# Which engine copies the transposed probabilities out of PSUM in the first and last attention

## The diff under test

Where `parted` is true, VectorE copies both banks of the even step of a pair and ScalarE both banks of the odd step. The semaphores now belong to the bank and not to the engine, and the wait for the last `pv` of the old probabilities is made in the first two steps of a half phase. The copies' number, size and places stay.

```diff
--- before.py
+++ after.py
@@ -72,6 +72,12 @@
         if given:
             self.projections = [("Q", 0), ("V", 1)]
         self.schedule = fills
+
+    def banks_of(self, engine, s):
+
+        if self.parted:
+            return (0, 1) if (s % 2 == 0) == (engine == "dve") else ()
+        return (0,) if engine == "act" else (1,)
 
     def fills(self, kind):
 
@@ -452,8 +458,7 @@
                 dve_chain = shared("att_dve_chain")
                 prob_ready = shared("att_prob_ready")
                 tr_ready = shared("att_tr_ready")
-                evac_act = shared("att_evac_act")
-                evac_dve = shared("att_evac_dve")
+                evacuated = [shared(f"att_evacuated{i}") for i in range(2)]
                 fill_ready = shared("att_fill_ready")
                 fill_taken = shared("att_fill_taken")
                 pv_ready = shared("att_pv_ready")
@@ -656,8 +661,8 @@
 
                     def pv_waits(ph, hf):
 
-                        pe.wait_ge(evac_act, count(ph, steps, half * (hf + 1)))
-                        pe.wait_ge(evac_dve, count(ph, steps, half * (hf + 1)))
+                        pe.wait_ge(evacuated[0], count(ph, steps, half * (hf + 1)))
+                        pe.wait_ge(evacuated[1], count(ph, steps, half * (hf + 1)))
                         if att.given and hf == 0:
                             pe.wait_ge(v_loaded, count(ph, 16, 16))
                         if not (ph[0] == "first" and hf == 0):
@@ -671,7 +676,7 @@
                         pe.wait_ge(prob_ready, count(ph, steps, s + 1))
                         for i in range(2):
                             if not (ph[0] == "first" and s == 0):
-                                pe.wait_ge(evac_dve if i else evac_act, count(ph, steps, s))
+                                pe.wait_ge(evacuated[i], count(ph, steps, s))
                             for j in range(4):
                                 kt = 4 * i + j
                                 last = nc.tensor.transpose(TR[i][:, j * P:(j + 1) * P],
@@ -873,11 +878,12 @@
 
                     def evacuate(ph, s):
                         hf, h, q = s // half, s % nh, s // nh % 2
-                        act.wait_ge(tr_ready, count(ph, 2 * steps, 2 * s + 1))
-                        if s % half == 0 and ph[0] != "first":
-                            act.wait_ge(pv_ready, count(ph, 2, hf - 1))
-                        nc.scalar.copy(probT[:, hf, h, 0:4, q * P:(q + 1) * P],
-                                       TR[0][:, :].rearrange("p (k q) -> p k q", q=P)).then_inc(evac_act, 1)
+                        for i in att.banks_of("act", s):
+                            act.wait_ge(tr_ready, count(ph, 2 * steps, 2 * s + i + 1))
+                            if s % half < 2 and ph[0] != "first":
+                                act.wait_ge(pv_ready, count(ph, 2, hf - 1))
+                            nc.scalar.copy(probT[:, hf, h, 4 * i:4 * i + 4, q * P:(q + 1) * P],
+                                           TR[i][:, :].rearrange("p (k q) -> p k q", q=P)).then_inc(evacuated[i], 1)
 
                     def high_parts(dst, src, lo, hi):
                         for kt in range(KT):
@@ -1091,11 +1097,13 @@
 
                     def evacuate(ph, s):
                         hf, h, q = s // half, s % nh, s // nh % 2
-                        dve.wait_ge(tr_ready, count(ph, 2 * steps, 2 * s + 2))
-                        if s % half == 0 and ph[0] != "first":
-                            dve.wait_ge(pv_ready, count(ph, 2, hf - 1))
-                        nc.vector.tensor_copy(probT[:, hf, h, 4:8, q * P:(q + 1) * P],
-                                              TR[1][:, :].rearrange("p (k q) -> p k q", q=P)).then_inc(evac_dve, 1)
+                        for i in att.banks_of("dve", s):
+                            dve.wait_ge(tr_ready, count(ph, 2 * steps, 2 * s + i + 1))
+                            if s % half < 2 and ph[0] != "first":
+                                dve.wait_ge(pv_ready, count(ph, 2, hf - 1))
+                            nc.vector.tensor_copy(probT[:, hf, h, 4 * i:4 * i + 4, q * P:(q + 1) * P],
+                                                  TR[i][:, :].rearrange("p (k q) -> p k q", q=P)
+                                                  ).then_inc(evacuated[i], 1)
 
                     def low_parts(done, parts, src, lo, hi):
                         for kt in range(KT):
```

## The computation

```python
Q = split_heads(queries @ Wq.T + bq)      # queries = layernorm(x)
K = split_heads(keys @ Wk.T + bk)         # keys = values = ctx_1024
V = split_heads(values @ Wv.T + bv)
e = jnp.einsum('bhmd,bhnd->bhmn', Q, K)
a = jax.nn.softmax(e, axis=-1)
O = jnp.einsum('bhmn,bhnd->bhmd', a, V)
O = O.transpose(0, 2, 1, 3).reshape(O.shape[0], O.shape[2], H * DH)
return O @ Wo.T + bo
```

## Where the time went without the edit

| | before |
|---|---|
| time, median of 3 | 2501.14 us (2500.92 to 2503.81) |
| profiled execution: its own time | 2498.89 us |
| profiled execution: span | 2497.0 us |
| TensorE busy (PE) | 2099.4 us, 84% |
| VectorE busy (DVE) | 1277.9 us, 51% |
| ScalarE busy (ACT) | 973.6 us, 39% |
| mean granted TensorE clock | 0.925 |

### Its profile

How to read it: one execution, slowest core, us unless ns; L and a number is a source line. 1 busy time by engine, 2 the same in 40 slices (tenths; PEclk the granted TensorE clock), 3 DMA queues, 4 the chain that set the end, 5 groups by cost and what they waited for, 6 DMA issues and landing times. The chain is left out here.

```text
span 2497.0 us, 41038 instructions
## 1 busy us (share of the span) xinstructions
PE 2099.4 (84%) x14394; PEld 1591.9 (64%) x14395; DVE 1277.9 (51%) x2357; ACT 973.6 (39%) x1760; POOL 320.2 (13%) x360
## 2 busy tenths in 40 slices
PE   5999999998897796589999855489999995888964
PEld 3777777776786365455666544366677663688964
DVE  4556556563223345477777751366766664421111
ACT  3555455452333113256656611155555553111100
POOL 1111111112102000001000001211211112200002
PEclk9999999998999898799999967699999997899987
DMA  2400000004425200000000003201111101402232
GB/s 67 126 10 9 9 9 9 9 10 151 153 88 161 94 1 3 29 9 1 10 9 0 3 1 121 75 26 36 32 34 32 44 23 47 160 23 92 89 120 66
DMA packets 80802, 124.37 MB, mean 50 GB/s; under 512 B 10794, under 2 KB 62002, under 8 KB 77234
## 3 DMA queue, kind: packets, MB, share of 16 engines
q1 hardware_dynamic: 63832, 100.34, 12.2%
q10 hardware_dynamic: 13056, 12.59, 1.5%
q0 software_dynamic: 3840, 10.49, 1.3%
HBM read 91.27 MB, written 32.11 MB: 49 GB/s over the span
## 5 line engine op out<-in xcount | busy, mean ns | idle before, releaser
L677 PE MATMUL psum<-ident,L_prob 128*128 128x128 f32 x3136 | 422.2, 278 | 51.0 <-ACT L_probT L879 49.7
L677 PEld LDWEIGHTS psum<-ident,L_prob 128*128 128x128 f32 x3136 | 349.0, 142 | 163.6 <-ACT L_prob L818 83.0
L818 ACT ACTIVATE L_prob<-psum,L_negmax 128x1024 f32<-128x1024 f32 x256 | 285.5, 1116 | 340.9 <-DVE L_negmax L947 340.9
L1097 DVE COPY L_probT<-psum 128x512 f32<-128x512 f32 x392 | 270.6, 690 | 205.6 <-PE psum L677 205.1
L947 DVE TENSOR_REDUCE L_negmax<-psum 128x1 f32<-128x1024 f32 x256 | 301.5, 1219 | 122.9 <-PE psum L636 122.9
L651 PE MATMUL psum<-L_probT,L_V 128*64 128x256 f32 (+2 forms) x3200 | 351.1, 389 | 10.5 <-ACT L_probT L879 6.0
L636 PE MATMUL psum<-L_K,L_Q 64*128 64x512 f32 (+1 forms) x2048 | 295.6, 417 | 14.9 <-ACT L_prob L818 7.8
L651 PEld LDWEIGHTS psum<-L_probT,L_V 128*64 128x64 f32 (+2 forms) x3200 | 192.6, 131 | 151.3 <-issue 73.5
L879 ACT COPY L_probT<-psum 128x512 f32<-128x512 f32 x392 | 226.0, 577 | 138.2 <-PE psum L677 138.2
L636 PEld LDWEIGHTS psum<-L_K,L_Q 64*128 64x128 f32 (+1 forms) x2048 | 181.6, 188 | 78.4 <-issue 30.0
L818 ACT ACTIVATE L_prob<-L_prob,L_negmax 128x1024 f32<-128x1024 f32 x128 | 147.1, 1149 | 156.3 <-DVE L_negmax L967 153.6
(11 more groups left out here) (333 smaller groups left out, 2675.4 us busy)
## 6 DMA issues: line engine op xcount, KB each, us to landing
L3f_up_sb<-in_L3f_up SPq DMA_DIRECT2D x8, 1888.0 KB
k_ahead<-ahead_stage ACTq DMA_DIRECT2D x32, 256.0 KB, 5.4
L0f_up_sb<-in_L0f_up SPq DMA_DIRECT2D x8, 1024.0 KB
L_k_raw<-k_ahead SPq DMA_DIRECT2D x16, 512.0 KB, 3.3
L3f_down_sb<-in_L3f_down SPq DMA_DIRECT2D x8, 944.0 KB
v_ahead<-ahead_stage ACTq DMA_DIRECT2D x16, 256.0 KB, 4.0
L_mraw<-in_L_mask SPq DMA_DIRECT2D x2, 2048.0 KB, 10.3
L_V<-v_ahead SPq DMA_DIRECT2D x16, 256.0 KB, 2.6
```

The source lines that it names most:

```text
L677: last = nc.tensor.transpose(TR[i][:, j * P:(j + 1) * P], prob[:, s % att.probs, kt * P:(kt + 1) * P], ident[:])
L818: nc.scalar.activation(prob[:, s % att.probs, :], src, ACT.Exp, bias=negmax[:, s:s + 1], accum_out=sums[:, s:s + 1]).then_inc(prob_ready, 1)
L1097: nc.vector.tensor_copy(probT[:, hf, h, 4:8, q * P:(q + 1) * P], TR[1][:, :].rearrange("p (k q) -> p k q", q=P)).then_inc(evac_dve, 1)
```

## Forecast, written ahead of the run

TensorE was taken to bound both attentions; 11 us from output-projection pairs and 4 us ahead of probabilities times values, all in the last attention, sum to 15 us, nothing elsewhere, giving 2486 us, range 2479 to 2496.

## Measured

New time over old: 0.9875, so faster.

| | before | after |
|---|---|---|
| time, median of 6 | 2500.43 us (2491.85 to 2503.81) | 2469.19 us (2459.19 to 2472.24) |
| ratio, with its 95% interval | | 0.9875 (0.9853 to 0.9897) |
| profiled execution: its own time | 2498.89 us | 2459.19 us |
| profiled execution: span | 2497.0 us | 2457.4 us |
| TensorE busy | 2099.4 us | 2084.0 us |

The kernel is 31 us faster, twice the 15 us forecast, and outside the range of 2479 to 2496 us. The profiled execution after is the fastest of its six, so the two traces differ by 40 us, some 9 us more than the medians.

What follows compares the result with a forecast made beforehand.

Steps and rivals of the forecast that it cites:

- the 15 us forecast: Whole kernel: 11 us from output-projection pairs plus 4 us ahead of probabilities times values, all in the last attention.
- That TensorE bounds both attentions: Both attentions: TensorE sets the time, busy 489.27 of 493 us in the first and 364.86 of 380 in the last.
- That the waits for the copies in the last attention go: Last attention: TensorE's copy waits, 14.6 us in 34 transposes and 4.5 us in 14 probabilities-times-values blocks, were expected to go.
- the forecast's row: Profile row for a stretch of the last attention: TensorE waits 14.6 us in 34 transposes, put down to ScalarE's copy.
- No new wait for bank 1: Output-projection pairs, last attention: bank 1 ready near 1883.85 at worst, when TensorE turns to it, so no new wait.
- 0.35 us saved in each output-projection pair: Last attention, pairs with only the output projection as filler: about 0.35 us saved in each of 32, 11 us.
- the forecast's own floor: Same pairs: odd transposes then held by that step's probabilities, whose last instruction ends at 1883.14, or by the filler.
- The idle time given in a row: Output-projection pair of the last attention: profile row showing 0.56 us idle before the odd transposes start at 1883.76.
- 4 us saved ahead of the probabilities times values, from moving the odd steps: Last attention: VectorE's odd-step bank 1 copy stands behind a cast of Q, ScalarE's would not: 4 us saved.
- Nothing in the first attention, and nothing extra at the ends of either: First attention gives nothing, TensorE being busy 489.27 of 493 us; the 15 us sum has no separate term for ends.
- The way to a slower kernel, two copies in a row ending one copy late: Both attentions: TensorE waits 0.2 us in each of 128 pairs, 10 us still won, 2517 us; slower by over 0.2%: 0.05.

## Afterwards

### Why the kernel became faster, and by twice the forecast

**The main cause.** TensorE sets the pace in both attentions. Before, ScalarE copied bank 0 of every step, and in the even step that copy stood in its queue behind the second of two exponentials of 1.11 us and its read instruction of 0.19 us. In two of the four pairs of a phase of the last attention only an output projection of 0.86 us lies between the even and the odd transposes, and TensorE stood there until the bank was free. With the change VectorE, which has ended its maxima, copies both banks during that exponential. One phase of the last attention went from 28.56 to 27.20 us, 17.7 us over its 13 middle phases. With the new assignment in the last attention alone the kernel took 2471.15 us against 2499.54, ratio 0.9897 (0.9877 to 0.9917), which is 28 us; the whole change gave 31. That the place in the queue does the larger part of it is shown by two kernels: with the old assignment and ScalarE's even copy moved ahead of its second exponential the waits ahead of the transposes vanished and the phase took 27.85 us (0.71 of the 1.36 us); with one bank each in every step but VectorE on bank 0, in both attentions, it took 27.65 us (0.91). The Trainium skill, "PSUM — Partial Sum Buffer", Engine vs sequencer instructions, says that the queues of ScalarE and VectorE are strictly first in, first out; the trace agrees: in the pair that was read, bank 0 was full by about 1881.8 (an estimate, half way through the even transposes that start at 1881.24 and take 1.09 us), and its copy began at 1883.04, as soon as the exponential was through.

**That TensorE bounds both attentions: right.** It was busy 489 of 493 us in the first and 365 of 380 in the last, and after the change all of 370 us in the last.

**That the waits for the copies in the last attention go: right.** Over the whole attention those ahead of transposes fell from 19.0 us (the forecast's row had 14.6, as its stretch left out the start) to 3.4, and 4.5 us ahead of the probabilities times values became none. No new wait for bank 1 appeared in the middle phases, where TensorE now has none at all.

**0.35 us saved in each output-projection pair: wrong, and the step whose mechanism failed.** The prediction held that the odd transposes would then wait for the exponential beside them, as if it made their own probabilities. But the kernel makes the exponentials of the next pair while it transposes this one; after the change the weight load of such transposes began 0.3 us before the exponential's last instruction ended. Nothing but the filler held them. From the projection's start to the odd transposes it was 1.59 us in one of the two pairs and 1.20 in the other before, and 0.86 after: 0.73 and 0.34 us, 1.07 in a phase and not 0.70, which is 4.8 us more over 13 phases. Nor did the forecast's own floor give 0.35: from the end of that exponential's last instruction at 1883.14 to the transposes at 1883.76 it is 0.62 us. The idle time given in a row was a second trap. It said 0.56 us for the 0.73, as the matmuls' ends are modelled: with no wait at all the projection's 1.03 us reach beyond the next start, 0.86 us after its own. Start to start shows the loss.

**4 us saved ahead of the probabilities times values, from moving the odd steps: the wait went, but the odd steps aren't what pays for it.** With only the odd steps moved to ScalarE this wait went, and the wait for bank 0 grew by the same 4.1 us over 13 phases, so that a phase shortened by 0.14 us alone. The two waits are in one loop: taking one away lets TensorE come sooner to the other. With only the even steps moved to VectorE both waits went from the middle phases and a phase shortened by 1.24 of the 1.36 us, as VectorE's cast of Q, behind which its copy stands, took 0.80 us there and 1.34 before.

**Nothing in the first attention, and nothing extra at the ends of either: wrong, a term left out, and the larger part of the miss.** Its middle phases didn't move, 32.65 and 32.61 us. But in its first phase, where the first pairs have no probabilities times values, TensorE stood 1.49 us for bank 0, and its end stood 1.52 us for the last reciprocals, which VectorE took behind its copy of the last odd step. The sum was made from the waits in the middle of the attention and left most of the ends out. With the new assignment in the first attention alone the kernel took 2495.12 us against 2499.54, ratio 0.9982 (0.9969 to 0.9994). The last attention has the same two ends, and the forecast had only about 2 of its 15 us for its first, second and last phase. From the first of its projections of Q to the third it took 57.30 us before and 52.32 with the new assignment in the last attention alone, 5.0 us less, of which 3.7 are shorter waits for bank copies (6.4 to 2.7 us) and the rest goes with a clock that rose sooner. From its last projection of Q to the next norm's transposes it took 58.31 us with the old assignment and 54.49 with the new one, in two traces with the high clock at that place, so 3.8 us; 61.37 us in the trace before, where the clock fell there. So of the 16 us by which the forecast was short, about 5 come from the size of the saving in a pair and about 11 from the ends: 4.4 in the first attention, and in the last 5.0 and 3.8 in place of 2.

**TensorE's clock at those ends was in no term either: open, and in part luck.** Where the wait for the reciprocals stayed, the 32 matmuls behind it took 3.67 us in four ends of ten and 4.3 to 5.7 in six; where the change had removed it they took 3.67 in all six. That it is the idle time that brings the clock down fits these counts; no run tried that wait alone. At the start of the first attention the traces differ as well (groups of the first projections 3.71 us apart in six and 2.44 in two, one of them the trace after), and there the change can't be the cause, since nothing differs ahead of it. From the first projection to the first transposes it is 28.8 us in the trace before and 22.4 in the trace after. The Trainium skill, "TensorE: Matmul & The Clock Gate", Part 1, The HAM clock gate, says that the number of slow matmuls at a kernel's start varies from run to run of the same kernel; the traces agree. These 6.4 us are luck of the two traces and can be a part of why they are 40 us apart and the medians 31.

**The way to a slower kernel, two copies in a row ending one copy late: didn't come as a whole.** In the middle phases of both attentions TensorE has something to do for longer than a second copy of 0.60 us takes (two in a row 1.29 us, one 0.69). In the first and last phases, which lack some of the filler, it waits for VectorE's copies, up to 1.24 us once. In most of these places it waited longer for ScalarE's before (2.64 us at the place of the 1.24). In the last two pairs of the first attention and the last of the last, where ScalarE is through with its exponentials by about the time the bank is full, the new order is the slower one: 0.60 and 0.44 us in place of 0.43 and 0.33, and 0.44 in place of 0.33. The last pair of the first attention, before and after:

```profile
561.50 1.11 PE L677 MATMUL psum<-ident,L_prob 128*128 128x128 f32 x8 [0.33 <-ACT L_probT L879]
553.86 1.16 PE L682 MATMUL psum<-ident,L_prob 128*128 128x128 f32 x8 [0.44 <-DVE L_probT L1104]
```

### What to carry to other kernels

When two engines share the emptying of PSUM, ask for each copy what stands ahead of it in its engine's queue when the bank is full, and give the bank that TensorE wants first to the engine whose long work is over by then. Before taking another dependency as the new floor, check in the code which iteration's data it is: in a pipelined loop the instruction beside a wait may belong to the next round. A wait that is taken away in a loop can come back as a longer wait at the next place (here 4.1 us of it did), so waits in one loop are not priced one by one, and the first and last rounds of a loop, with their own waits, belong in the sum.

### What the runs showed of the hardware that was not expected

VectorE's cast of Q (128x512, SBUF to SBUF) took 0.43 us in the last attention's first two projections, where no subtraction of GpSimd ran when it began. In the later phases, where it met one, it took 0.74 to 0.81 us in some kernels and 1.19 to 1.35 in others (1.54 and 1.56 once each), by how late that subtraction ended: in all 112 of these casts in eight traces it ended 0.27 to 0.30 us after the subtraction. Kernel before, alone and then beside a subtraction, and then kernel after:

```profile
1633.30 0.43 DVE L985 CAST L_Q<-L_q_raw 128x512 fp32r<-128x512 f32 x1
2005.91 1.28 DVE L985 CAST L_Q<-L_q_raw 128x512 fp32r<-128x512 f32 x1
2005.62 1.28 POOL L1148 TENSOR_TENSOR L_K<-L_k_raw,L_K 128x512 fp32r<-128x512 f32 x1 [12.20 <-ACT L_K L810]
```

```profile
1998.70 0.75 DVE L991 CAST L_Q<-L_q_raw 128x512 fp32r<-128x512 f32 x1
1997.90 1.28 POOL L1156 TENSOR_TENSOR L_K<-L_k_raw,L_K 128x512 fp32r<-128x512 f32 x1 [11.99 <-ACT L_K L815]
```

The subtraction ends at 2006.90 and 1999.18, the cast at 2007.19 and 1999.45. The Trainium skill, "SBUF — State Buffer", SBUF: two separate sides, says that VectorE and GpSimd share a pair of ports as an exclusive lock: a VectorE instruction in a mode that uses two ports, or a GpSimd one, whichever starts first, holds it for its whole length, and the other blocks fully. These ends agree with it, if the cast is such an instruction, which no view here shows; no run moved the subtraction alone.
